# The last two graph layers: values made earlier, copied later, and unread matmuls between transposes

## Chip, cores and metric

One Trainium2 chip, all 8 cores. Each core works out one of the eight batches alone, with no exchange between cores. The metric is the device time in microseconds of the slowest core.

## What is computed

Four graph layers in a row, each behind a layer norm and a ReLU, each added to the running features `x` (1024 nodes, 64 features, float32). The change touches the last two, which are attention over a graph of 1024 x 1024 edges:

```python
h = jnp.maximum(_layernorm(x), 0.0)
h = h @ weight                                   # layer 2; layer 3: h @ W.T
e = leaky_relu((h @ a[:64])[:, :, None] + (h @ a[64:])[:, None, :], 0.2)
e = adj * e                                      # layer 2
e = jnp.where(adj > 0, e, -9e15)                 # layer 3
x = x + softmax(e, axis=-1) @ h + bias           # layer 2
x = x + elu(softmax(e, axis=-1) @ h)             # layer 3
```

## The kernel before, in words

Both layers are one class, `EdgeLayer`, used twice (`layer2`, `layer3`). The 1024 rows of the attention matrix are worked through in 8 tiles of 128 rows. Every engine has its own program, written out by hand in the order in which the engine shall do it; semaphores tie the programs together, and an instruction that waits holds up all that is behind it on its engine.

The head of a layer (`tensor`, lines 1405 to 1421) stands on TensorE: the normed features are transposed into `x_t` (L1391), copied to SBUF in two halves by ScalarE (L1633) and VectorE (L1539). Then come the values: `value_rows` (L1397) multiplies one tile of `x_t` by the weights, which gives 64 values and the two edge numbers of each node of the tile. `columns` (L1403) spreads the edge numbers of the other end over all partitions, half by half, into `ps_d`. Before, TensorE makes the value row of tile 0, both column products, then the value rows of tiles 1 to 3 and 4 to 7. VectorE copies the values to SBUF with `copy_values` (L1481) in three pieces: tile 0, tiles 1 to 3, tiles 4 to 7. The second and third copy stand behind the masking of tile 0.

Then for each tile i:

- ScalarE, `lean(i)` (L1605): the score, a leaky ReLU of `ps_d` with tile i's column of `values` as the bias. It waits for the copies (`v_copied`) at tiles 0, 1 and 4.
- VectorE, `edges(i)` (L1489 in layer 2, L1493 in layer 3): the mask, with the row's extreme as a by-product. In layer 2 GpSimd turns its sign (L1665).
- ScalarE, `exp(i)` (L1611): the exponential, with the row's sum. ScalarE's order is lean(0), then for each i lean(i+1), for some tiles half the untying of tile i-1, exp(i).
- TensorE, `turn_tile(i)` (L1429): 16 transposes into `turn`.
- `untie`: the transposed tile is copied from PSUM to SBUF, for the tiles 0, 2, 4, 6 and 7 half by ScalarE (L1616) and half by VectorE (L1500), for the others all by VectorE (L1504). There is one buffer for transposed tiles in PSUM, so `turn_tile(i)` waits for both halves of tile i-1.
- TensorE, `sum_piece` (L1444): for a pair of tiles, the product of the transposed weights with all values, in four steps. The pair of tiles 0 and 1 is summed behind the transposes of tiles 2 (two steps) and 3 (two steps).
- VectorE, `copy_sums` (L1515), which stands ahead of `edges(5)` and `edges(7)` in its order, then TensorE's `fold_piece` (L1455), then VectorE's `output`.

`keep_busy` (L1386) multiplies the unit matrix by a piece of the adjacency and writes what nobody reads: 128, 512 or, new, 256 columns. Before, it stands in the head only: a few times ahead of and between the transposes of the features, and three times with 512 columns behind the value rows. A float32 matmul appears in the trace as two passes, so eight passes of L1444 are four matmuls.

Of the kernel before, what the change touches and what calls it, by code (L numbers as in the profile page):

```python
# [12 lines left out]
P = 128  # L13
# [4 lines left out]
TPH = HALF // P  # L18
# [1283 lines left out]
class EdgeLayer:  # L1302
# [77 lines left out]
    def tensor(self, pe):  # L1380
        nc, halves, ident, ps_d, turn = self.nc, self.halves, self.ident, self.ps_d, self.turn
        PIECES, COLS, x_t, values, pt = self.PIECES, self.COLS, self.x_t, self.values, self.pt

        def keep_busy(to, times):
            for _ in range(times):
                nc.tensor.matmul(to, ident[:], self.pairs[:, 0, 0:to.shape[-1]], start=True, stop=True)  # L1386

        def turn_rows(q):
            pe.wait_ge(self.norm.normed, q + 1)
            for k in range(TPH * q, TPH * (q + 1)):  # L1390
                last = nc.tensor.transpose(ps_d[0:F, k * P:(k + 1) * P], self.hx[:, k, :], ident[:])  # L1391
            last.then_inc(self.xt_turned, 1)

        def value_rows(q, tiles):
            for k in tiles:
                rows = x_t[:, k * P:(k + 1) * P]
                last = nc.tensor.matmul(self.ps_z[q][:, k % TPH * COLS:(k % TPH + 1) * COLS], rows, self.w_all[:],  # L1397
                                        start=True, stop=True)
            last.then_inc(self.v_made, 1)

        def columns(q):
            pe.wait_ge(self.xt_copied[q], 1)
            nc.tensor.matmul(ps_d[:, halves[q]], self.w_d[:], x_t[:, halves[q]], start=True, stop=True)\  # L1403
                .then_inc(self.d_made, 1)

        keep_busy(turn[:, halves[0]], self.warm)
        keep_busy(turn[:, 0:P], 1)
        turn_rows(0)
        keep_busy(turn[:, 0:P], 2)
        turn_rows(1)  # L1410
        pe.wait_ge(self.w_ready, 3)
        keep_busy(turn[:, 0:P], 1)
        pe.wait_ge(self.xt_copied[0], 1)
        value_rows(0, (0,))
        columns(0)
        keep_busy(turn[:, 0:P], 1)
        columns(1)
        pe.wait_ge(self.v_copied, 1)
        value_rows(0, (1, 2, 3))
        value_rows(1, range(TPH, NT))  # L1420
        keep_busy(self.ps_out[1], 3)

        def turn_tile(i):
            pe.wait_ge(self.exped, i + 1)
            if i >= 1:
                pe.wait_ge(self.untied, 2 * i)
            for m in range(NT):
                for j, rows in enumerate((slice(0, F), slice(F, P))):
                    last = nc.tensor.transpose(turn[:, j * HALF + m * F:j * HALF + (m + 1) * F],  # L1429
                                               self.prob[i % 4][rows, m * P:(m + 1) * P], ident[rows, rows])  # L1430
                    if m == NT - 1:
                        last.then_inc(self.turned[j], 1)

        def sum_piece(n, steps):
            first, count = PIECES[n]
            for step in steps:
                if step == 0:
                    pe.wait_ge(self.untied, 2 * (first + count))
                    pe.wait_ge(self.v_copied, 3)
                    if n >= 2:  # L1440
                        pe.wait_ge(self.zs_copied, n - 1)
                for row in range(2):
                    m = 2 * step + row
                    last = nc.tensor.matmul(self.sums_of(n)[row * F:(row + 1) * F, :], values[:, m, 0:F],  # L1444
                                            pt[:, m, first * P:(first + count) * P], start=(m < 2),
                                            stop=(m >= NT - 2))
                if step == TPH - 1:
                    last.then_inc(self.summed, 1)

        def fold_piece(n):  # L1450
            pe.wait_ge(self.zs_copied, n + 1) if n < 3 else pe.wait_ge(self.zs_copied_late, n - 2)
            if n >= 2:
                pe.wait_ge(self.made, n - 1)
            for i in range(PIECES[n][1]):
                last = nc.tensor.matmul(self.ps_out[n % 2][:, i * F:(i + 1) * F], self.zs[n % 2][:, i * P:(i + 1) * P],  # L1455
                                        self.fold[:], start=True, stop=True)
            last.then_inc(self.folded, 1)

        for i in range(NT - 1):
            turn_tile(i)  # L1460
            if i in (4, 6):
                fold_piece(i // 2 - 2)
            if i in (2, 4):
                sum_piece(i // 2 - 1, (0, 1))
            if i in (3, 5):
                sum_piece(i // 2 - 1, (2, 3))
            if i == 6:
                sum_piece(2, range(TPH))
        turn_tile(NT - 1)
        sum_piece(3, range(TPH))  # L1470
        fold_piece(2)
        sum_piece(4, range(TPH))
        fold_piece(3)
        fold_piece(4)

    def vector(self, dve, following):
# [3 lines left out]
        def copy_values(q, first, count):  # L1480
            nc.vector.tensor_copy(self.values[:, first:first + count, :],  # L1481
                                  self.ps_z[q][:, first % TPH * COLS:(first % TPH + count) * COLS]
                                  .rearrange("p (k c) -> p k c", c=COLS)).then_inc(self.v_copied, 1)

        def edges(i):
            p, c = prob[i % 4][:], slice(i, i + 1)
            dve.wait_ge(self.leaned, i + 1)
            if weighted:
                nc.vector.tensor_tensor_reduce(out=p, in0=p, in1=self.pairs[:, i, :], scale=1.0, scalar=-3.0e38,  # L1489
                                               op0=ALU.mult, op1=ALU.max, accum_out=self.peak[:, c])\  # L1490
                    .then_inc(self.peaked, 1)
            else:
                nc.vector.tensor_tensor_reduce(out=p, in0=p, in1=self.mask[:, i, :], scale=-1.0, scalar=3.0e38,  # L1493
                                               op0=ALU.add, op1=ALU.min, accum_out=self.negmax[:, c])\
                    .then_inc(self.masked, 1)

        def untie(i):
            dve.wait_ge(self.turned[1], i + 1)
            if i in self.SPLIT:
                nc.vector.tensor_copy(self.half_of(i, 1), turn[:, self.halves[1]].rearrange("p (m n) -> p m n", n=F))\  # L1500
                    .then_inc(self.untied, 1)
            else:
                dve.wait_ge(self.turned[0], i + 1)
                nc.vector.tensor_copy(self.pt[:, :, i * P:(i + 1) * P].rearrange("p m (j n) -> p m j n", j=2),  # L1504
                                      turn[:].rearrange("p (j m n) -> p m j n", j=2, n=F)).then_inc(self.untied, 2)

        def invert(tiles, of):
            dve.wait_ge(self.exped, of)
            nc.vector.reciprocal(self.rowinv[:, tiles], self.rowsum[:, tiles]).then_inc(self.inverted, 1)
# [28 lines left out]
        dve.wait_ge(self.xt_turned, 2)  # L1538
        nc.vector.tensor_copy(self.x_t[:, self.halves[1]], self.ps_d[0:F, self.halves[1]]).then_inc(self.xt_copied[1], 1)  # L1539
        dve.wait_ge(self.v_made, 1)  # L1540
        copy_values(0, 0, 1)
        for i in range(NT):
            edges(i)
            if i == 0:
                dve.wait_ge(self.v_made, 2)
                copy_values(0, 1, 3)
                dve.wait_ge(self.v_made, 3)
                copy_values(1, TPH, TPH)
            else:
                untie(i - 1)  # L1550
            if i in (2, 4, 6):
                invert(slice(i - 2, i), i)
            if i in (4, 6):
                copy_sums(i // 2 - 2)
            if i in (5, 7):
                output(i // 2 - 2)
# [36 lines left out]
    def scalar(self, act, following):  # L1593
# [3 lines left out]
        def lean(i):  # L1597
            if i == 0:
                act.wait_ge(self.d_made, 2)
            if i in (0, 1, TPH):  # L1600
                act.wait_ge(self.v_copied, (0, 1, TPH).index(i) + 1)
            if i >= 4:
                for j in range(2):
                    act.wait_ge(self.turned[j], i - 3)
            fn(prob[i % 4][:], self.ps_d[:], ACT.Prelu, bias=self.values[:, i, F:F + 1], alpha=self.SLOPE)\  # L1605
                .then_inc(self.leaned, 1)
# [29 lines left out]
        for i in range(NT):  # L1636
            if i + 1 < NT:
                lean(i + 1)
            if i >= 1 and i - 1 in self.SPLIT:
                untie(i - 1)  # L1640
            exp(i)
# [100 lines left out]
```

## Time and profile before

| | us |
|---|---|
| device time, median of 3 runs | 454.58 |
| the runs | 454.27 to 474.25 |
| the profiled execution: time | 453.85 |
| the profiled execution: span of the slowest core (core 5) | 452.1 |
| spans of the eight cores | 449.0 to 452.1 |

Busy shares of the span on core 5: TensorE 86%, VectorE 70%, ScalarE 67%, GpSimd 36%. Layer 2's first score starts at 382.56 us of the span, layer 3's at 418.41. The times in the rows are microseconds from the span's start on that core. In the rows PE is TensorE, PEld its weight loads, DVE VectorE, ACT ScalarE, POOL GpSimd; L1605 is line 1605 of the kernel before. A busy time counts matmuls by modelled ends. The granted clock (PEclk) is 1.00 for 2.4 GHz and 0.50 for 1.2 GHz.

### The profile page before, as it was taken

Reading aid. Unit: us, or ns where it says so; the run is one execution under the profiler, and the core shown is the slowest. Engines: PE = TensorE matmul, PEld = TensorE weight load, DVE = VectorE, ACT = ScalarE, POOL = GpSimd, SP = SyncE. Lnnn points to the kernel's source line nnn. Section 1 sums busy time; section 2 is a strip of 40 time slices with the busy share of each in tenths; the row PEclk is TensorE's granted clock in tenths of the full one; section 3 lists DMA queues with packets and bytes.
Section 4 is the critical chain, followed back from the end, with each engine's and each line's share of the span. In section 5 each row is a group of like instructions: output and inputs, shape, how many; then the busy total and the mean of one; then the engine's idle time right before and its main releaser. Section 6 shows DMA issues by size and latency. Waiting matters only on the chain.

```text
span 452.1 us, 7855 instructions; the slowest of 8 cores (449.0 to 452.1 us)
## 1 busy us (share of the span) xinstructions
PE 390.9 (86%) x3058; PEld 196.1 (43%) x3058; DVE 315.0 (70%) x575; ACT 304.7 (67%) x471; POOL 164.4 (36%) x140
## 2 busy tenths in 40 slices
PE   7665899898995788999999999999997899689684
PEld 6563333333341244444444443444442456356453
DVE  4578788999937697666767675757631955775683
ACT  5363968999843597676858585858542846875883
POOL 3201677999942164333324243434310001000003
PEclk9858699999998899999999999999999999889888
DMA  5860000000000000000000000000000000000001
GB/s 145 252 117 2 1 1 0 0 0 1 0 3 1 0 1 1 1 1 1 2 1 0 1 2 1 0 1 1 1 2 0 2 1 0 1 1 1 1 2 23
DMA packets 9332, 6.56 MB, mean 15 GB/s; under 512 B 7120, under 2 KB 8272, under 8 KB 9296
## 3 DMA queue, kind: packets, MB, share of 16 engines
q1 hardware_dynamic: 9296, 6.07, 5.5%
q8 instruction: 24, 0.39, 0.3%
q14 instruction: 12, 0.10, 0.1%
HBM read 5.81 MB, written 0.26 MB: 13 GB/s over the span
## 4 chain that ended last, share of the span: by engine, by line
PE 43%; DVE 12%; ACT 7%; issue 5%; DVEq 0%; POOL 0%; ACTq 0%
PE bank L700 10%; PE bank L851 10%; DVE l_prob L645 5%; PE bank L673 5%; PE bank L712 3%; PE bank L1444 3%; DVE l_pt L692 2%; ACT l_prob L1605 2%; ACT l_prob L1611 2%; PE bank L1429 2%; PE bank L883 2%; PE bank L868 2%; ACT l_prob L652 1%; PE bank L844 1%; PE bank L1403 1%
## 5 line engine op out<-in xcount | busy, mean ns | idle before, releaser
L645 DVE CUSTOM_DVE_ANT_0 l_prob<-bank,mask 128x1024 f32<-128x1024 f32 x72 | 87.9, 1222 | 52.8 <-PE bank L851 51.9
L663 POOL TENSOR_SCALAR l_prob<-l_prob,l_rowinv 128x1024 f32<-128x1024 f32 x64 | 71.6, 1119 | 113.9 <-DVE l_rowinv L659 113.8
L652 ACT ACTIVATE l_prob<-l_prob,l_negmax 128x1024 f32<-128x1024 f32 x72 | 82.8, 1150 | 18.5 <-DVE l_negmax L645 18.5
L160 POOL TENSOR_TENSOR l_r<-l_r,l_ex 128x1024 f32<-128x1024 f32 x32 | 76.0, 2394 | 37.1 <-ACT l_ex L537 37.0
L851 PE MATMUL bank<-y,xt 64*128 64x512 f32 x256 | 71.0, 631 | 1.5 <-DVE y L989 1.0
L685 ACT ACTIVATE l_pt<-bank 128x512 f32<-128x512 f32 x72 | 43.0, 598 | 42.0 <-PE bank L673 41.4
L673 PEld LDWEIGHTS bank<-ident,l_prob 64*128 64x128 f32 x1152 | 46.5, 138 | 53.1 <-issue 45.4
L673 PE MATMUL bank<-ident,l_prob 64*128 64x64 f32 x1152 | 48.8, 224 | 9.3 <-DVE l_pt L692 8.6
L700 PE MATMUL bank<-l_pt,twin 128*64 128x512 f32 x224 | 56.6, 608 | 0.0
L692 DVE COPY l_pt<-bank 128x512 f32<-128x512 f32 x72 | 48.5, 673 | 7.8 <-PE bank L673 7.8
L531 ACT ACTIVATE l_r<-l_zc,l_nagg 128x1024 f32<-128x1024 f32 x32 | 36.6, 1145 | 15.8 <-DVE l_zc L371 15.8
L485 DVE TENSOR_TENSOR l_u<-l_r,l_ps_d 128x1024 f32<-128x1024 f32 x32 | 39.0, 1220 | 11.7 <-PE l_ps_d L177 9.3
L851 PEld LDWEIGHTS bank<-y,xt 64*128 64x128 f32 x256 | 20.3, 186 | 41.3 <-DVE l_negmax L645 25.7
L194 PE MATMUL l_ps_c<-l_u,fold 128*64 128x512 f32 x128 | 34.1, 611 | 0.0
L537 ACT ACTIVATE l_ex<-l_r 128x1024 f32<-128x1024 f32 x32 | 33.3, 1043 | 0.0
L177 PE MATMUL l_ps_d<-l_chl,l_sel 128*128 128x512 f32 x64 | 23.8, 454 | 5.4 <-DVE l_u L485 4.3
L177 PEld LDWEIGHTS l_ps_d<-l_chl,l_sel 128*128 128x128 f32 x64 | 9.8, 192 | 32.8 <-DVE l_u L485 26.3
L1429 PE MATMUL bank<-ident,l_prob 64*128 64x64 f32 x256 | 13.5, 257 | 11.0 <-ACT l_prob L1611 9.1
L1605 ACT ACTIVATE l_prob<-bank,layer_values 128x1024 f32<-128x1024 f32 x16 | 17.7, 1109 | 7.2 <-PE bank L1403 4.0
L371 DVE SCALAR_TENSOR_TENSOR l_zc<-l_h_t,l_agg,l_ps_a 128x1024 f32<-128x1024 f32 x16 | 20.4, 1276 | 0.1
L371 DVE SCALAR_TENSOR_TENSOR l_zc<-l_h_t,l_agg,l_ps_b 128x1024 f32<-128x1024 f32 x16 | 20.4, 1276 | 0.0
L1444 PE MATMUL bank<-l_pt,layer_values 128*64 128x256 f32 (+1 forms) x160 | 19.6, 384 | 0.0
(286 smaller groups left out, 549.2 us busy)
## 6 DMA issues: line engine op xcount, KB each, us to landing
pairs<-in_adj_dram SPq DMA_DIRECT2D x4, 1024.0 KB, 12.5
l_ww<-in_L_gnn_Wh_dram SPq DMA_DIRECT2D x2, 256.0 KB, 17.1
x<-in_x_dram SPq DMA_DIRECT2D x1, 256.0 KB, 3.0
l_r<-in_L_gnn_H_dram SPq DMA_DIRECT2D x1, 256.0 KB, 3.0
l_wo<-in_L_gnn_W_out_dram SPq DMA_DIRECT2D x1, 256.0 KB, 15.2
out_dram<-x SPq DMA_DIRECT2D x1, 192.0 KB, 2.3
l_w_in<-in_L_gnn_W_dram SPq DMA_DIRECT2D x2, 32.0 KB, 2.6
l_fcw<-in_L_gnn_fcW_dram SPq DMA_DIRECT2D x2, 32.0 KB, 5.4
```

What stands on the lines that cost most here:

```text
L160: nc.gpsimd.tensor_tensor(r[s % 4][:], r[s % 4][:], ex[s % 2][:], ALU.add).then_inc(S["t_done"], 1)
L371: stt(out=zc[s % 2][:], in0=h_t[:], scalar=agg2[:, s:s + 1], in1=(ps_a, ps_b)[s % 2][:], op0=ALU.subtract, op1=ALU.mult).then_inc(S["zc_do ...
L485: tt(u[n % 2][:], r[n % 4][:], ps_d[:], ALU.mult).then_inc(S["u_done"], 1)
L531: fn(r[s % 4][:], zc[s % 2][:], ACT.Relu, bias=nagg2[:, s:s + 1], scale=-1.0).then_inc(S["r_done"], 1)
L645: self.nc.vector.tensor_tensor_reduce(out=self.prob[i % 4][:], in0=score, in1=mask, scale=-1.0, scalar=3.0e38, op0=ALU.add, op1=ALU.min, a ...
L652: self.nc.scalar.activation(self.prob[i % 4][:], self.prob[i % 4][:], ACT.Exp, bias=self.negmax[:, c], scale=-1.0, accum_out=self.rowsum[: ...
L663: self.nc.gpsimd.tensor_scalar(self.prob[i % 4][:], self.prob[i % 4][:], self.rowinv[:, i % 4:i % 4 + 1], 1.0, ALU.mult, ALU.mult).then_in ...
L673: last = self.nc.tensor.transpose(self.ps_turn[j][:, m * F:(m + 1) * F], self.prob[i % 4][rows, m * P:(m + 1) * P], ident[rows, rows])
L685: self.nc.scalar.activation(self.part(u, i, 0), self.ps_turn[0][:].rearrange("p (m n) -> p m n", n=F), ACT.Copy).then_inc(self.untied[0], 1)
L692: self.nc.vector.tensor_copy(self.part(u, i, 1), self.ps_turn[1][:].rearrange("p (m n) -> p m n", n=F))\
L700: last = self.nc.tensor.matmul(self.ps_z[q * F:(q + 1) * F, :], values[m], self.pt[u % 2][:, m, q * HALF:(q + 1) * HALF], start=(m == 0), ...
L851: last = nc.tensor.matmul(slot(u, i)[:, halves[q]], rows[part, i * P:(i + 1) * P], columns[q][part, :], start=True, stop=True)
```

## The change

Four edits, all in `EdgeLayer`, so each counts twice. TensorE makes the value rows of tiles 0 and 1 ahead of the column products and those of tiles 2 and 3 behind them. VectorE copies tiles 0 and 1 together, tiles 2 and 3 behind the mask of tile 0, and tiles 4 to 7 behind the mask of tile 1 and ahead of the untying of tile 0. ScalarE's scores wait for these copies at tiles 0, 2 and 4. TensorE does one `keep_busy` behind the transposes of tiles 0 and 1 (512 columns) and of tiles 2 and 3 (256 columns), ahead of the sums there.

```diff
         pe.wait_ge(self.xt_copied[0], 1)
-        value_rows(0, (0,))
+        value_rows(0, (0, 1))
         columns(0)
         keep_busy(turn[:, 0:P], 1)
         columns(1)
         pe.wait_ge(self.v_copied, 1)
-        value_rows(0, (1, 2, 3))
+        value_rows(0, (2, 3))
         value_rows(1, range(TPH, NT))
         keep_busy(self.ps_out[1], 3)
...
         for i in range(NT - 1):
             turn_tile(i)
+            if i < 2:
+                keep_busy(self.ps_out[1], 1)
+            if i in (2, 3):
+                keep_busy(self.ps_out[1][:, 0:2 * P], 1)
             if i in (4, 6):
                 fold_piece(i // 2 - 2)
...
         dve.wait_ge(self.v_made, 1)
-        copy_values(0, 0, 1)
+        copy_values(0, 0, 2)
         for i in range(NT):
             edges(i)
             if i == 0:
                 dve.wait_ge(self.v_made, 2)
-                copy_values(0, 1, 3)
+                copy_values(0, 2, 2)
+            if i == 1:
                 dve.wait_ge(self.v_made, 3)
                 copy_values(1, TPH, TPH)
-            else:
+            if i >= 1:
                 untie(i - 1)
...
-            if i in (0, 1, TPH):
-                act.wait_ge(self.v_copied, (0, 1, TPH).index(i) + 1)
+            if i in (0, 2, TPH):
+                act.wait_ge(self.v_copied, (0, 2, TPH).index(i) + 1)
```

TensorE's order from the first transposed tile of layer 2 to the second pair of sum steps, before (-) and now (+); the names in brackets are output and inputs, `bank` is PSUM, `l_prob` a tile of exponentials, `pairs` the adjacency:

```order
-L1429 MATMUL bank<-ident,l_prob 128x64 x48
-L1444 MATMUL bank<-l_pt,layer_values 64x256 x4
-L1429 MATMUL bank<-ident,l_prob 128x64 x16
+L1429 MATMUL bank<-ident,l_prob 128x64 x16
+L1386 MATMUL bank<-pairs,ident 128x512
+L1429 MATMUL bank<-ident,l_prob 128x64 x16
+L1386 MATMUL bank<-pairs,ident 128x512
+L1429 MATMUL bank<-ident,l_prob 128x64 x16
+L1386 MATMUL bank<-pairs,ident 128x256
+L1444 MATMUL bank<-l_pt,layer_values 64x256 x4
+L1429 MATMUL bank<-ident,l_prob 128x64 x16
+L1386 MATMUL bank<-pairs,ident 128x256
```

Behind each of the first four groups of 16 transposes stands one matmul from the adjacency; the order is otherwise the same.

VectorE's order at the head of layer 2, before:

```order
L1481 COPY layer_values<-bank 128x66
L1489 ISA l_prob,layer_peak<-l_prob,pairs 128x1024
L1489 ISA layer_peak 128x1
L1481 COPY layer_values<-bank 128x198
L1481 COPY layer_values<-bank 128x264
L1489 ISA l_prob,layer_peak<-l_prob,pairs 128x1024
```

and now, where the same lines have the numbers 1485 and 1493:

```order
L1485 COPY layer_values<-bank 128x132
L1493 ISA l_prob,layer_peak<-l_prob,pairs 128x1024
L1493 ISA layer_peak 128x1
L1485 COPY layer_values<-bank 128x132
L1493 ISA l_prob,layer_peak<-l_prob,pairs 128x1024
L1493 ISA layer_peak 128x1
L1485 COPY layer_values<-bank 128x264
L1504 COPY l_pt<-bank 128x8x64
```

One tile's 66 columns went from the second copy into the first, and the third copy went from ahead of the second mask to behind it. The order of layer 3 changes in the same way.

## Rows read from the trace of the kernel before

**Rows 1.** The page's first line.

```profile
span 452.1 us, 7855 instructions; the slowest of 8 cores (449.0 to 452.1 us)
```

**Rows 2.** Chain that ended last, layer 2 of core 5: start us, us, what.

```profile
382.56 1.12 ACT l_prob L1605
...
383.71 1.23 DVE l_prob L1489
...
384.94 0.29 DVE layer_values L1481
...
385.25 1.11 ACT l_prob L1605
386.37 1.13 ACT l_prob L1611 x2
387.50 1.00 ACT l_prob L1605
388.50 0.49 ACT l_pt L1616
...
393.50 1.90 PE bank L1444 x8
...
396.45 1.93 PE bank L1444 x8
...
398.40 0.42 DVE layer_zs L1515
...
399.88 0.09 DVE layer_peak L1489
...
400.27 0.02 ACT l_prob L1611
```

**Rows 3.** Stretches of core 5: length, then PE, PEld, DVE, ACT, POOL busy; clock.

```profile
388.40:391.70 3.30, 0.71 (x16) 0.57 (x16) 2.45 (x4) 3.30 (x6) 0.19 (x1) 1.00 0.03 5
422.60:425.90 3.30, 0.76 (x17) 0.57 (x16) 2.60 (x4) 3.30 (x7) 0.00 (x0) 1.00 0.00 0
391.80:398.50 6.70, 6.12 (x52) 3.65 (x54) 4.86 (x10) 6.31 (x10) 0.38 (x2) 0.50 0.00 0
426.00:432.60 6.60, 5.08 (x56) 3.58 (x56) 4.26 (x8) 5.94 (x9) 0.00 (x0) 0.50 0.00 0
401.00:404.00 3.00, 1.94 (x31) 1.30 (x33) 2.68 (x6) 2.65 (x5) 0.19 (x1) 1.00 0.00 0
```

**Rows 4.** The same view, two stretches of core 4.

```profile
378.30:381.60 3.30, 3.30 (x18) 2.03 (x17) 0.09 (x1) 1.54 (x3) 0.00 (x0) 1.00 0.00 0
...
388.70:391.90 3.20, 1.50 (x34) 1.33 (x36) 2.45 (x5) 3.20 (x7) 0.19 (x1) 1.00 0.02 5
```

**Rows 5.** The same view, core 0 in layer 2 and core 7 in layer 3.

```profile
386.00:400.00 14.00, 9.67 (x108) 6.18 (x108) 10.61 (x21) 12.43 (x19) 0.95 (x5) 0.76 0.00 1
...
421.00:434.00 13.00, 8.60 (x112) 5.74 (x114) 10.48 (x21) 12.65 (x20) 0.00 (x0) 0.87 0.00 1
```

**Rows 6.** Timeline, layer 2 of core 5: start us, us, instructions, idle before and releaser.

```profile
382.37 1.67 PE L1397 MATMUL bank<-layer_w_all,layer_x_t 64*128 64x66 f32 x14
...
383.96 2.84 PE L1386 MATMUL bank<-pairs,ident 128*128 128x512 f32 x6
...
386.27 1.14 ACT L1611 ACTIVATE l_prob<-l_prob,layer_negmax 128x1024 f32<-128x1024 f32 x1
...
387.55 0.71 PE L1429 MATMUL bank<-ident,l_prob 64*128 64x64 f32 x16 [0.74 <-ACT l_prob L1611]
...
392.38 1.11 PE L1429 MATMUL bank<-ident,l_prob 64*128 64x64 f32 x16 [1.50 <-ACT l_prob L1611]
...
399.62 1.08 PE L1444 MATMUL bank<-l_pt,layer_values 128*64 128x256 f32 x8
```

**Rows 7.** Timeline, layer 3 of core 5.

```profile
419.81 2.84 PE L1386 MATMUL bank<-pairs,ident 128*128 128x512 f32 x6
...
422.11 1.14 ACT L1611 ACTIVATE l_prob<-l_prob,layer_negmax 128x1024 f32<-128x1024 f32 x1
...
435.63 1.15 ACT L1611 ACTIVATE l_prob<-l_prob,layer_negmax 128x1024 f32<-128x1024 f32 x1
```

## The prediction

> **What bounds the kernel now.** I read the span first [rows 1]: 452.1 us on the slowest core in an execution of 453.85 us, so 1.75 us lie around the span. That execution is 0.73 us under the median of the runs, 454.58. The change touches the last two layers only, about 380 to 452 us, so everything below comes from that stretch of core 5.
>
> The chain of waits [rows 2] shows how such a layer starts. ScalarE scores tile 0 (L1605) at 382.56, VectorE masks it (L1489), VectorE then copies values (L1481), and only behind that copy, at 385.25, does ScalarE score tile 1. A chain that goes DVE, DVE, ACT with a copy between is a wait on the copy and not on the mask. From there the chain stays on ScalarE, which shows its pace: 1.13 for an exponential, 1.00 for a score, 0.49 for a half copy of a transposed tile. Then the chain leaves ScalarE: TensorE's sums (L1444) take 1.90 and 1.93, VectorE copies them out at 398.40, masks tile 5, and the exponential of tile 5 can start only at 400.27.
>
> Why the sums are late is read from the stretches [rows 3]. From 388.40 to 391.70 TensorE worked 0.71 of 3.30 us, and from 391.80 to 398.50 its granted clock was 0.50, that is 1.2 GHz. Layer 3 repeats it: 0.76 of 3.30 us, then 0.50 from 426.00 to 432.60. The other cores lose it too: of 16 rows, two for each of eight cores, the first and the last are shown, with mean clocks of 0.76 and 0.87 [rows 5]. The price of the low clock is in the timeline: sixteen transposes take 0.71 at 387.55 and 1.11 at 392.38, eight passes of sums 1.08 at 399.62 against the 1.90 above [rows 2, 6].
>
> **The change part by part.** I replay layer 2 of core 5 with these durations.
>
> *A value row moved ahead of the columns.* Fourteen value passes take 1.67 us [rows 6], a tile is two of them: 0.24. TensorE is without a gap there, so the score of tile 0 moves from 382.56 to 382.80. At the least this is nothing, at the most 0.24, and I take 0.24. The row is saved again behind the columns, so the three unread products still start near 383.96 and end near 386.80 (2.84 long).
>
> *The score of tile 1 no longer waits for the second copy.* It follows tile 0 at once, while VectorE masks tile 0 from 383.95 to 385.18 (1.15 behind the score, 1.23 long). From the end of a mask to the exponential layer 2 needs 0.30 us, by way of GpSimd (399.97 to 400.27 in rows 2). So the exponential of tile 0 starts at 385.48, not 386.27 [rows 6]: 0.8 earlier. What is late next is ScalarE itself: 1.13 + 1.00 + 0.49 puts the exponential of tile 1 at 388.1, and 1.13 + 1.00 that of tile 2 at 390.2.
>
> *The copy of the last four tiles' values moved behind the mask of tile 1.* The nearest row is a copy of 256 columns, 0.42 [rows 2]. The mask of tile 1 now follows tiles 2 and 3's copy (about 0.3) and ends near 386.7, the copy near 387.1. Behind it VectorE's queue holds the untying of tile 0, whose transposes start 1.28 behind the exponential (386.27 to 387.55 in rows 6) and are done near 387.5: cover 0.4, cost nothing. If that cover were gone, the untying and with it the second tile's transposes would be later by what is missing. Tile 4's score, which waits for this copy, is not due before 391.
>
> *Unread products behind four tiles' transposes.* Three of 512 columns take 2.84, so one takes 0.95 and one of 256 columns 0.47 at the full clock. Tile 0's transposes run from 386.8 to 387.5, the product to 388.5; tile 1's exponential lets its transposes start at 389.4, so 0.9 is spare. Tile 1's product ends at 391.05, and tile 2 comes at 391.6 (VectorE has to untie tile 1 first): 0.5 spare. These two are hidden. TensorE then works 1.66 us in each round of some 2.6, where it worked 0.71.
>
> *What the clock does.* Core 5 worked 1.94 of 3.00 us from 401.00 to 404.00 and kept 1.00 [rows 3]; core 4 worked 1.50 of 3.20 from 388.70 to 391.90, in mostly transposes, and lost the clock [rows 4]. The new rounds (1.66 of 2.6, 64%) lie at the first of these; the poorest part of them, 388.5 to 391.8, holds 0.71 + 0.95 + 0.2, or 1.86 of 3.3 us: above the stretch that fell, but not by much. I take it that the clock holds.
>
> The Trainium skill speaks against that (TensorE: Matmul & The Clock Gate, section Part 4: PE-mode transpose): a transpose does not count as busy for the clock in the way other matmuls do. By that only the products would count, the clock would fall as before, and the sum would be that of the first rival. Core 4's stretch agrees with it as well as with plain busy time, so no row here decides.
>
> *The sum in layer 2.* Tile 2: transposes 391.6 to 392.3, product to 392.8, sums to 393.85 (1.08). ScalarE's half copy of it ends near 392.9, the exponential of tile 3 starts there, its transposes at 394.25: 0.71 + 0.47 + 1.08 end at 396.5. Here the small product is paid, 0.47, since the copy of the sums waits for it; the first one still has 0.4 to spare. The copy starts at 396.55 against 398.40, and all behind it moves along: the exponential of tile 5 from 400.27 to 398.4. Gain 1.85, of it 0.8 from the head and 1.05 from the clock.
>
> *Layer 3.* There is no step on GpSimd, so the exponential of tile 0 comes at 421.05 against 422.11 [rows 7]. But the unread products start at 419.81 and take 2.84, to 422.65, and tile 0's transposes were due at 422.33: 0.3 is lost, and 0.8 is left at tile 1. Then as above: tile 2's transposes at 427.4, tile 3's at 430.0, its sums done at 432.2, their copy at 432.25. A mask (from 0.33 behind that copy's start, 1.23 long) gives the exponential of tile 5 at 433.85 against 435.63: gain 1.8.
>
> Sum for core 5: 1.85 + 1.8, near 3.6. The profiled execution would take 453.85 - 3.6 = 450.25; as a median of runs 454.58 - 3.6 = 451.0.
>
> **The rivals.**
>
> *The clock falls all the same (slower).* For it: the transposes of core 4's stretch, and core 4 once fell behind 3.30 busy of 3.30 us [rows 4], column products and value rows on 64 rows, which busy time alone does not explain. Against it: the 1.94 of 3.00. Then the products are a load at 1.2 GHz on TensorE's path: in layer 2 from 391.6 on 1.11 + 0.95 + 1.93, twice, ends near 399.6 against 398.4, 1.2 later; in layer 3 from 427.4 the same eight microseconds end at 435.4 against some 433.7, or at 434.2 if the clock comes back at 432.7: 0.2 to 1.7 later. With 1.2 and the middle, 0.95, that is 2.15 more: 456.7. It decides when tile 2's transposes take 1.1 instead of 0.7.
>
> *The clock falls in one layer, or on some cores.* The fall comes at another place on each core (the two means of rows 5), and the slowest core sets the time. One layer lost: -1.8 + 1.1, so 0.7 under now: 453.9.
>
> *Only the head's gain stays.* From 391.80 to 398.50 ScalarE is busy 6.31 of 6.70 us [rows 3]: an engine that full leaves a faster TensorE little to give. Against it: the chain leaves ScalarE at 393.50 and comes back at 400.27 by way of the sums. Then 0.8 in each layer stays: 453.0.
>
> *The wait only moves.* If the score of tile 2, which now waits for the copy of tiles 2 and 3, came too late, the head would gain nothing; that copy is due at 385.5 and the score at 386.6, so I give it no share of its own.
>
> **How the numbers follow.** The forecast, 451.0, has 0.66; the clock falling everywhere 0.10; in part 0.12; the head alone 0.12. Around the forecast I allow 1.4 below (a layer whose small product is hidden too, twice 0.47, and the value row free, 0.24, on each layer). Above, the range takes in the head alone and part of the partial fall: 449.6 to 454.4 leaves out less than 0.2. Two per cent, about what a measurement of this kernel can tell from no change, is 9.1 us; no case reaches 445.5 or 463.7. So faster 0.02, same 0.95, slower 0.03.
>
> **What would show it.** In the profile after: the score of tile 1 starts directly behind tile 0's in both layers; TensorE's clock reads 1.00 from 386 to 434; tile 2's and 3's transposes take 0.7; in layer 2 the copy of the first sums stands 13.75 us behind the layer's first score (396.55 less 382.80) instead of 15.84 (398.40 less 382.56). Wrong would be a stretch at 0.50 in either layer, the first transposes delayed by more than 0.3, or an exponential of tile 0 that is not 0.8 us earlier.

## The result, and the profile after

The changed kernel is faster by a little: ratio to the kernel before 0.9931, 95% interval 0.9907 to 0.9955 (medians of 20 runs each: 452.47 and 454.87 us; the ratio leaves disturbed runs out, the medians do not). Of 454.6 us that is 3.1 us, between 2.0 and 4.2, so it lies within the two per cent that the prediction calls the same. The forecast was 3.6.

The time of the slowest core also holds what the first two layers do: in the two profiled executions the cores reach layer 2 by 2 and 3 us apart. So the change is better read as the length of the two layers it touches, from the start of layer 2's first feature transpose to the end of layer 3's last addition. For the slowest core of the kernel before (core 5) that is 378.05 to 447.97 + 0.29, or 70.21 us:

```profile
378.05 0.63 PE L1391 MATMUL bank<-ident,hx 128*64 128x128 f32 x4
...
447.97 0.29 DVE L1580 TENSOR_TENSOR x<-x,layer_new 128x128 f32<-128x128 f32 x1
```

The profiled execution of the changed kernel took 450.72 us. Its slowest core is core 1, and the page's first line answers to [rows 1]:

```profile
span 448.9 us, 7887 instructions; the slowest of 8 cores (446.1 to 448.9 us)
```

Core 1 enters layer 2 at 378.39, within 0.34 us of core 5 above, so times of the two can be laid side by side. In the timeline of core 1 (start us, us, what) the two scores of tiles 0 and 1 are now one merged row of two; the copy of 264 columns, the unread products and the last addition are there too (L1610, L1485 and L1585 are the old L1605, L1481 and L1580):

```profile
378.39 0.63 PE L1391 MATMUL bank<-ident,hx 128*64 128x128 f32 x4
...
383.13 2.12 ACT L1610 ACTIVATE l_prob<-bank,layer_values 128x1024 f32<-128x1024 f32 x2 [1.97 <-PE bank L1403]
...
386.80 0.42 DVE L1485 COPY layer_values<-bank 128x264 f32<-128x264 f32 x1
...
387.13 0.71 PE L1429 MATMUL bank<-ident,l_prob 64*128 64x64 f32 x16
...
387.77 1.12 PE L1386 MATMUL bank<-pairs,ident 128*128 128x512 f32 x2
387.91 0.69 DVE L1504 COPY l_pt<-bank 128x512 f32<-128x512 f32 x1 [0.68 <-PE bank L1429]
...
389.74 0.71 PE L1429 MATMUL bank<-ident,l_prob 64*128 64x64 f32 x16 [0.85 <-ACT l_prob L1616]
...
391.96 0.71 PE L1429 MATMUL bank<-ident,l_prob 64*128 64x64 f32 x16 [0.45 <-ACT l_prob L1616]
...
392.60 0.70 PE L1386 MATMUL bank<-pairs,ident 128*128 128x256 f32 x2
...
393.23 1.08 PE L1444 MATMUL bank<-l_pt,layer_values 128*64 128x256 f32 x8
...
444.80 0.29 DVE L1585 TENSOR_TENSOR x<-x,layer_new 128x128 f32<-128x128 f32 x1
```

The length is 445.09 - 378.39 = 66.70 us, and it is 66.68 to 66.70 on all eight cores, where before it was 69.25 to 70.23. The transposes of tile 2 (391.96) take 0.71 where they took 1.11 [rows 6].

The chain of waits (start us, us, what) answers to [rows 2]. Between the first score and the first exponential there is no copy any more, only the mask and GpSimd; further down the chain leaves ScalarE as before, but through transposes, the small product and sums at the high clock:

```profile
383.13 1.12 ACT l_prob L1610
...
384.28 1.23 DVE l_prob L1493
...
385.61 0.20 POOL layer_negmax L1670
...
385.83 1.24 ACT l_prob L1616 x2
...
394.61 0.71 PE bank L1429 x16
395.33 0.63 PE bank L1386 x2
395.96 1.04 PE bank L1444 x8
...
397.02 0.42 DVE layer_zs L1519
...
398.67 0.20 POOL layer_negmax L1670
...
398.89 0.02 ACT l_prob L1616
```

The stretches of [rows 3], 0.34 us later since core 1 is, in layer 2, and stretches of the same kind in layer 3, which core 1 enters 1.40 us earlier (length; then PE, PEld, DVE, ACT, POOL busy; clock). In layer 2 TensorE is busy for 2.00 of 3.30 us where it was 0.71, and the clock behind is 1.00 where it was 0.50; in layer 3 it is 2.54 of 3.30 and 1.00.

```profile
388.74:392.04 3.30, 2.00 (x21) 0.98 (x22) 2.45 (x5) 3.30 (x6) 0.19 (x1) 1.00 0.02 5
392.14:398.84 6.70, 6.40 (x80) 4.11 (x77) 5.74 (x11) 6.10 (x9) 0.55 (x3) 1.00 0.00 0
...
422.00:425.30 3.30, 2.54 (x20) 0.99 (x20) 2.54 (x4) 3.30 (x5) 0.00 (x0) 1.00 0.00 0
425.40:432.00 6.60, 5.97 (x75) 3.87 (x74) 5.76 (x11) 6.60 (x11) 0.00 (x0) 1.00 0.00 1
```

The other seven cores read 1.00 as well from 376 to 436 us.

### The profile page after: what moved, and what is told of

It is laid out like the page before. It is cut to its first block, busy times and chain, and to the rows that moved or that the text cites. A ratio compares the mean times of both kernels' runs of the same rounds, so it can differ in the third digit from the quotient of the medians.

```text
span 448.9 us, 7887 instructions; the slowest of 8 cores (446.1 to 448.9 us)
## 1 busy us (share of the span) xinstructions
PE 397.3 (89%) x3074; PEld 198.5 (44%) x3074; DVE 314.8 (70%) x575; ACT 304.7 (68%) x471; POOL 164.5 (37%) x140
## 4 chain that ended last, share of the span: by engine, by line
PE 44%; DVE 11%; ACT 7%; issue 5%; DVEq 0%; POOL 0%
PE bank L700 11%; PE bank L851 10%; DVE l_prob L645 5%; PE bank L673 5%; PE bank L712 3%; ACT l_prob L1616 2%; DVE l_pt L692 2%; PE bank L1444 2%; PE bank L883 2%; PE bank L868 2%; ACT l_prob L1610 2%; PE bank L1386 1%; ACT l_prob L652 1%; PE bank L1429 1%; PE bank L844 1%
## 5 line engine op out<-in xcount | busy, mean ns | idle before, releaser
L851 PE MATMUL bank<-y,xt 64*128 64x512 f32 x256 | 72.4, 645 | 1.2 <-DVE y L989 1.0
L673 PE MATMUL bank<-ident,l_prob 64*128 64x64 f32 x1152 | 48.8, 224 | 9.0 <-DVE l_pt L692 8.6
L1386 PE MATMUL bank<-pairs,ident 128*128 128x512 f32 (+2 forms) x60 | 22.0, 481 | 0.0
L1610 ACT ACTIVATE l_prob<-bank,layer_values 128x1024 f32<-128x1024 f32 x16 | 17.5, 1107 | 4.5 <-PE bank L1403 4.5
L1616 ACT ACTIVATE l_prob<-l_prob,layer_negmax 128x1024 f32<-128x1024 f32 x16 | 18.3, 1146 | 2.4 <-POOL layer_negmax L1670 1.6
```

The lines of the kernel that those rows point to most:

```text
L673: last = self.nc.tensor.transpose(self.ps_turn[j][:, m * F:(m + 1) * F], self.prob[i % 4][rows, m * P:(m + 1) * P], ident[rows, rows])
L851: last = nc.tensor.matmul(slot(u, i)[:, halves[q]], rows[part, i * P:(i + 1) * P], columns[q][part, :], start=True, stop=True)
```

## The experiments

Each kernel was profiled on all cores; where a ratio stands, it was timed too. "Tiles" counts the layers, of 16 (two on each of eight cores), in which the clock fell to 0.50 behind the first transposed tile, "head" those in which it fell before that, about 5 to 7 us behind the layer's first feature transpose; one layer of the kernel before stands in both columns. Lengths come from rows of two decimals and hold within 0.01.

| kernel | length of both layers, us, least to most of 8 cores | tiles | head | ratio to before (95%) |
|---|---|---|---|---|
| before | 69.25 to 70.23 | 16 | 1 | |
| changed | 66.68 to 66.70 | 0 | 0 | 0.9931 (0.9907 to 0.9955) |
| head alone | 67.06 to 68.42 | 16 | 0 | 0.9957 (0.9921 to 0.9993) |
| products alone | 68.37 to 69.16 | 0 | 2 | 0.9987 (0.9955 to 1.0019) |
| no small products | 65.95 to 67.53 | 0 | 2 | 0.9922 (0.9890 to 0.9955) |
| transposes as products | 66.61 to 66.67 | 0 | 0 | |
| half products | 66.68 to 68.25 | 1 | 1 | |
| double products | 67.24 to 67.30 | 0 | 0 | |
| row between columns | 65.45 to 67.12 | 0 | 4 | |
| last version | 64.57 to 64.62 | 0 | 0 | 0.9919 (0.9884 to 0.9955) |
| last version, both behind | 64.58 to 66.18 | 0 | 5 | |
| last version again | 64.57 to 64.63 | 0 | 0 | |

### Head alone and products alone

Head alone is the changed kernel without its products:

```diff
-            if i < 2:
-                keep_busy(self.ps_out[1], 1)
-            if i in (2, 3):
-                keep_busy(self.ps_out[1][:, 0:2 * P], 1)
```

> Head alone: the value rows and copies as in the changed kernel, no unread products behind the transposes. The two layers' length, from layer 2's first feature transpose to layer 3's last addition, was 70.2 us on core 5 before and is 66.7 on every core now. My theory (head and clock are two separate gains): the exponential of tile 0 stays 0.8 us earlier in layer 2 and 1.05 in layer 3, the clock falls to 0.50 in both layers on every core, and the length is 68.6 (68.0 to 69.0). Rival (the low clock costs nothing, ScalarE's pace hides it): length 66.7 with the clock down all the same.

Products alone is the kernel before with these four lines.

> Unread products alone: the kernel before with the unread products behind the four tiles' transposes. My theory: the clock stays at 1.00 in both layers on every core, the exponential of tile 0 is where it was (3.7 us behind the first score), and the length of the two layers is 68.2 (67.8 to 68.6) instead of 70.2. Rival (low clock hidden): 70.2, no gain.

Head alone on core 5: 68.36 us, with the exponential of tile 0 where the changed kernel has it and the clock low, as the stretch of that core shows:

```profile
391.00:397.50 6.50, 5.56 (x48) 3.43 (x48) 5.12 (x9) 6.25 (x10) 0.38 (x2) 0.50 0.00 0
```

Products alone on core 5: 68.40 us, the clock at 1.00. From 70.21 that is 1.85 for the head and 1.81 for the products, 3.66 together; both together gave 3.52. So the two gains are separate and nearly add up, and the rival that ScalarE's pace hides the low clock is out: without the products the layers are up to 1.7 us longer. The expectation of head alone missed on three cores, which took 67.06: there the clock fell at another place in the rounds and came back sooner, so the low clock cost only 0.4. What the products are worth therefore depends on where the fall lies; the cores that take longest in these layers gain most. Two layers of products alone lost the clock already in the head, which was not expected, and took 0.75 us more each. In device time products alone is not told from the kernel before (0.9987, the interval holds 1); its gain is read from the profiles.

### Without the small products

```diff
-            if i in (2, 3):
-                keep_busy(self.ps_out[1][:, 0:2 * P], 1)
```

> The changed kernel without the two products of 256 columns behind tiles 2 and 3. My theory: with sums there, TensorE stays busy enough and the clock holds at 1.00; the sums end 0.5 us earlier, but the copy of them then waits for the untying of tile 3, so only about 0.15 us a layer is gained: length 66.4 (66.2 to 66.6). Rival (the small products are what carries the clock over tiles 2 and 3): the clock falls on some cores, and these take 67 to 68.

The clock held behind the tiles in all 16 layers, so the small products are not needed. On the six cores without a fall in the head the length was 65.95 to 66.01, a gain of 0.7 and not 0.3. The copy of the first sums now starts 18.28 us behind the first feature transpose in layer 2, where the untying of tile 3 ends, instead of 18.63: the wait that I named is there, but the small products had cost more than I took (below).

### What counts as work for the clock

```diff
-                keep_busy(self.ps_out[1], 1)
+                unread_transposes(8)
             if i in (2, 3):
-                keep_busy(self.ps_out[1][:, 0:2 * P], 1)
+                unread_transposes(4)
+        def unread_transposes(times):
+            for t in range(times):
+                m = t % TPH
+                nc.tensor.transpose(self.ps_out[1][:, m * P:(m + 1) * P], self.pairs[:, 0, m * P:(m + 1) * P], ident[:])
```

> The changed kernel with the unread products replaced by unread transposes of the adjacency, 8 of 128 columns in place of 512 columns, 4 in place of 256, about the same time on TensorE. My theory (any busy time on TensorE keeps the clock): 1.00 in both layers, length 66.7 within 0.3. Rival (a transpose does not count, as the Trainium skill has it in TensorE: Matmul & The Clock Gate, Part 4: PE-mode transpose): the clock falls to 0.50 in both layers on every core, length 69 or more.

The stretches from 376 to 436 us of the first and the last core:

```profile
376.00:436.00 60.00, 53.33 (x522) 36.11 (x522) 43.62 (x94) 47.13 (x75) 1.99 (x9) 1.00 0.01 1
...
376.00:436.00 60.00, 53.46 (x528) 36.35 (x529) 43.45 (x93) 47.45 (x73) 1.52 (x8) 1.00 0.01 1
```

A clock of 1.00 and the length of the changed kernel, with unread transposes alone in the gaps, where head alone, with nothing in them, lost the clock in all 16 layers: here a transpose counts. Where the Trainium skill (TensorE: Matmul & The Clock Gate, Part 4: PE-mode transpose) has it that a transpose does not count as busy in the same way, this run differs, and the run decides for these float32 transposes on all 128 rows.

Then the products cut to half:

```diff
             if i < 2:
-                keep_busy(self.ps_out[1], 1)
+                keep_busy(self.ps_out[1][:, 0:2 * P], 1)
```

> The changed kernel with the products behind tiles 0 and 1 cut from 512 to 256 columns. TensorE then works 1.2 us in a round of 2.6 instead of 1.66; the poorest 3.3 us hold 1.4, under the 1.50 of 3.20 that lost the clock before. My theory (busy time decides): the clock falls in layer 2 on those cores where that poorest part is met, some of the eight, and these take about 1 us more than 66.7; the others stay at 66.7. Rival (any product in the gap suffices): 1.00 and 66.7 on all cores.

One core of eight lost the clock behind the tiles: core 3 in layer 2, at 390.6, which made its layers 1.2 us longer. The same view, two stretches of core 3, and then the stretch of core 0 at the same place of its rounds:

```profile
387.20:390.50 3.30, 1.34 (x18) 0.87 (x18) 2.45 (x6) 3.30 (x7) 0.19 (x1) 1.00 0.02 5
390.70:393.90 3.20, 3.20 (x24) 2.05 (x26) 2.83 (x5) 2.96 (x5) 0.38 (x2) 0.50 0.00 0
...
388.00:391.30 3.30, 1.34 (x18) 0.87 (x18) 2.45 (x5) 3.30 (x7) 0.19 (x1) 1.00 0.03 5
```

Both did 1.34 of 3.30 us there; core 3 lost the clock behind it, core 0 did not. So the expectation held for the clock, one core of eight, and the fill cannot be halved without that. What differs between two cores with the same rounds is not in these rows; it stays open. Nor is busy time alone shown to decide: all 16 layers of this kernel have such a stretch of 1.34 of 3.30 us and 15 kept the clock, while core 4 of the kernel before lost it behind 1.50 of 3.20 [rows 4]. The other fall of this run, on core 1, was in the head.

### How much cover the products have

```diff
             if i < 2:
-                keep_busy(self.ps_out[1], 1)
+                keep_busy(self.ps_out[1], 2)
```

> The changed kernel with two products of 512 columns instead of one behind tiles 0 and 1 each. By the cover that I worked out (0.9 us behind tile 0, 0.5 behind tile 1), the first is just hidden and the second makes tile 2's transposes and all behind them 0.4 later in each layer: length 67.5 (67.2 to 67.8) at a clock of 1.00. Rival (there is more cover, TensorE is off the path there): 66.7. Rival (the matmuls behind them wait longer than their modelled time): 68.5 or more.

The length was 67.24 to 67.30 at a clock of 1.00: 0.6 more where 0.8 was expected, of it 0.20 in layer 2 and 0.36 in layer 3. TensorE's timeline on the slowest core, 4, in layer 2, which it enters at 378.34:

```profile
387.71 1.98 PE L1386 MATMUL bank<-pairs,ident 128*128 128x512 f32 x4
389.69 0.71 PE L1429 MATMUL bank<-ident,l_prob 64*128 64x64 f32 x16
390.32 1.98 PE L1386 MATMUL bank<-pairs,ident 128*128 128x512 f32 x4
392.24 0.71 PE L1429 MATMUL bank<-ident,l_prob 64*128 64x64 f32 x16
```

Tile 1's transposes start 11.35 us behind the first feature transpose (389.69 less 378.34), as in the changed kernel: the first pair of products is just hidden. Tile 2's start at 13.90 instead of 13.57 (391.96 less 378.39), 0.33 late: the second pair is not. In layer 2 only 0.20 of that goes on, since the exponential of tile 3 waits for GpSimd anyway and has some 0.1 to spare; layer 3, without that step, pays all of it.

### Tile 1's value row between the columns, and the last version

```diff
-        value_rows(0, (0, 1))
+        value_rows(0, (0,), done=False)
         columns(0)
-        keep_busy(turn[:, 0:P], 1)
+        value_rows(0, (1,))
         columns(1)
```

`done=False` leaves out the semaphore, so that it counts once for the two rows as before.

> The changed kernel with tile 1's value row not ahead of the two column products but between them, in the place of the unread product of 128 columns that stands there. My theory: the first score comes 0.24 + 0.25 earlier in each layer, 4.25 behind the first feature transpose instead of 4.74, and the length goes from 66.7 to 65.8, a little less than twice 0.5 since the three unread products of the head still end when they did. Rival (the column products wait for the second half of the features, not for TensorE): 66.2 or more. The head then holds column products and value rows only, on 64 rows; if these count less for the clock than their time, as the head's falls in three of the profiles suggest, one or two cores lose the clock in the head and take 1.5 more.

The first score came 4.13 us behind the first feature transpose in layer 2 instead of 4.74 (expected 4.25), and the four cores without a fall took 65.45 to 65.52, 1.2 less than the changed kernel where 0.9 was expected. The other four, not one or two, lost the clock once each in the head and took 1.6 more.

The last version has this, has no small products, and moves one of the head's three unread products ahead of the value rows of tiles 2 to 7 and drops another:

```diff
         columns(1)
+        keep_busy(self.ps_out[1], 1)
         pe.wait_ge(self.v_copied, 1)
         value_rows(0, (2, 3))
         value_rows(1, range(TPH, NT))
-        keep_busy(self.ps_out[1], 3)
+        keep_busy(self.ps_out[1], 1)
```

> All that gained so far, together: tile 1's value row between the column products, no products of 256 columns, and of the three unread products of the head one moved ahead of the value rows of tiles 2 to 7, one left behind them, one dropped. My theory: length 64.8 (64.5 to 65.2) on every core, without a fall of the clock in the head since 128 rows work in the middle of it; ratio to the kernel before 0.988. Rival (dropping the head's third product lets the clock fall ahead of tile 0): some cores 1 to 2 us longer. Rival (the head's gain is lost at tile 0, where VectorE's mask sets the pace): 65.9, as without the small products.

64.57 to 64.62 us on every core, no fall in any head: 2.1 less than the changed kernel and 5.6 less than core 5 before. In time its interval overlaps that of the changed kernel; that it is the better one is read from the profiles, and the ratio (expected 0.988) does not show it by itself. The ratio is worth 3.7 us (2.0 to 5.3), less than the 5.6 of core 5's length; where the rest goes was not followed up.

Does the moved product keep the clock, or was it luck? The next kernel differs from the last version in one place only, both products behind the value rows:

```diff
         columns(1)
-        keep_busy(self.ps_out[1], 1)
         pe.wait_ge(self.v_copied, 1)
         value_rows(0, (2, 3))
         value_rows(1, range(TPH, NT))
-        keep_busy(self.ps_out[1], 1)
+        keep_busy(self.ps_out[1], 2)
```

> The last version with both unread products of 512 columns behind the value rows, none ahead of them: the only difference to it is the place of one product. My theory (column products and value rows, on 64 rows, do not carry the clock for the time they take): the clock falls in the head of a few of the 16 layers (2 to 6), some 6 us behind the layer's first feature transpose, and each fall makes its layer 1.5 longer; layers without one are as long as before, 32.6 and 32.0. Rival (the falls come by chance, not from what stands in the head): as many as in the last version, 0 or 1.

> The last version once more, unchanged, beside the one above on the same chip: again no fall of the clock in any of the 16 heads, length 64.6 on all cores. If one or more heads lose the clock, the moved product only lowers the odds.

Five heads of 16 lost the clock with both products behind, and again none of 16 with one ahead. The falls cost 0.7 to 0.9 us each, less than the 1.5 expected, perhaps since one product less stands between the head and tile 0; that was not tried by itself. Core 3 with both behind, two stretches of the head:

```profile
378.40:381.70 3.30, 3.30 (x20) 2.26 (x19) 0.55 (x3) 1.93 (x4) 0.00 (x0) 1.00 0.00 0
381.90:385.10 3.20, 3.20 (x4) 0.81 (x3) 2.66 (x6) 2.62 (x4) 0.38 (x2) 0.50 0.00 0
```

and what TensorE did there (timeline): columns, value row, columns, value rows, with not one matmul on 128 rows from 378.28 to 381.65, where four passes then take 3.68 us:

```profile
378.28 1.07 PE L1404 MATMUL bank<-layer_x_t,layer_w_d 64*128 64x512 f32 x2
379.20 0.33 PE L1397 MATMUL bank<-layer_w_all,layer_x_t 64*128 64x66 f32 x2
379.37 1.07 PE L1404 MATMUL bank<-layer_x_t,layer_w_d 64*128 64x512 f32 x2
380.28 1.45 PE L1397 MATMUL bank<-layer_w_all,layer_x_t 64*128 64x66 f32 x12
381.65 3.68 PE L1386 MATMUL bank<-pairs,ident 128*128 128x512 f32 x4
```

The last version's second run, core 3, the same place: busy just as long, with a product on 128 rows in the middle, and the clock stays:

```profile
377.60:380.90 3.30, 3.30 (x11) 1.30 (x11) 0.55 (x3) 1.93 (x4) 0.00 (x0) 1.00 0.00 0
381.10:384.30 3.20, 2.76 (x28) 1.84 (x27) 2.70 (x6) 2.62 (x4) 0.38 (x2) 1.00 0.00 0
```

```profile
378.60 1.07 PE L1404 MATMUL bank<-layer_x_t,layer_w_d 64*128 64x512 f32 x2
379.60 1.12 PE L1386 MATMUL bank<-pairs,ident 128*128 128x512 f32 x2
380.66 1.55 PE L1397 MATMUL bank<-layer_w_all,layer_x_t 64*128 64x66 f32 x12
```

Over all profiles the heads divide by what stands in them: 0 falls of 32 with the moved product, 3 of 96 with the changed kernel's head, 3 of 32 with the head before, 9 of 32 without any product of 128 rows from the first columns to the end of the value rows.

## Why the prediction was right

*The head.* Right in both layers, by the rows of [rows 6, 7] and those above. The value row cost 0.23 (first score at 4.74 instead of 4.51 us behind the first feature transpose), the exponential of tile 0 came 0.78 earlier in layer 2 and 1.06 in layer 3 (forecast 0.8 and 1.06), and at tile 1 of layer 3, where the head's unread products are in the way, 0.89 was left (forecast 0.8). Layer 3 in the timeline, core 5 before and core 1 after:

```profile
413.39 0.63 PE L1391 MATMUL bank<-ident,hx 128*64 128x128 f32 x4
...
424.72 1.15 ACT L1611 ACTIVATE l_prob<-l_prob,layer_negmax 128x1024 f32<-128x1024 f32 x1
```

```profile
411.99 0.63 PE L1391 MATMUL bank<-ident,hx 128*64 128x128 f32 x4
...
419.65 1.15 ACT L1616 ACTIVATE l_prob<-l_prob,layer_negmax 128x1024 f32<-128x1024 f32 x1 [0.29 <-DVE layer_negmax L1497]
...
422.43 1.14 ACT L1616 ACTIVATE l_prob<-l_prob,layer_negmax 128x1024 f32<-128x1024 f32 x1
...
432.45 1.15 ACT L1616 ACTIVATE l_prob<-l_prob,layer_negmax 128x1024 f32<-128x1024 f32 x1 [0.37 <-DVE layer_negmax L1497]
```

*The copies.* Hidden as said: the third copy runs from 386.80 for 0.42 us, and the untying of tile 0, which it might have delayed, starts at 387.91, behind the transposes (387.13 for 0.71). The cover is 0.7 where I had 0.4.

*The clock.* It stayed at 1.00 through the tiles of all 16 layers of the profile, and did so with products or with transposes in the gaps. The forecast came true, but the comparison of busy times behind it is not shown to be the reason: half products kept the clock in 15 of 16 layers with less busy time than the stretch that lost it before, and heads lost it at 3.30 of 3.30 us. The tile transposes use 64 of the 128 rows (64*128 in the rows) and the fill uses all 128 (128*128), so whether the fill works by its time or by its rows was not separated. Nor is the clock safe in the head: kernels with the changed kernel's head lost it there in 3 of 96 layers, at 1.6 us each. The first rival (the clock falls all the same) and the second (in one layer, or on some cores) did not happen in the profiled run; the third (only the head's gain stays) fell to the comparison of head alone with the changed kernel, 68.36 to 66.69 on core 5.

*The sum.* For core 5 the layers became 3.52 us shorter; the forecast was near 3.6. By layers, the exponential of tile 5 came 1.72 earlier in layer 2 (forecast 1.85) and 1.78 in layer 3 (1.8). The copy of the first sums stands 13.89 us behind the first score in layer 2 (397.02 less 383.13), where 13.75 was forecast. The term that was mis-sized is the small product behind tile 3: I took 0.47, a half of the modelled 0.95; in the chain of the changed kernel it stands with 0.63 (395.33), and the copy of the first sums came 1.72 earlier (18.63 instead of 20.35 behind the first feature transpose) and not 1.85. The kernel without small products found 0.35 a layer there, until the untying of tile 3 became the wait, as I had it.

The total is closer than its parts. The forecast gives 1.6 to the head and some 2.0 to the clock; on core 5 head alone gained 1.85, and the products on top of it 1.67 (68.36 to 66.69). The two misses have opposite signs, and 0.3 of the second is the small product in two layers. The clock fell at another place of the rounds in head alone than in the kernel before, so this split is not a sharp one.

One price of the rivals holds a slip: with its own 433.7, the sums at 434.2 to 435.4 are 0.5 to 1.7 late and not 0.2 to 1.7, which puts the clock falling all the same at 456.9 instead of 456.7. Nothing else rests on it.

*The cover.* I had 0.9 spare behind tile 0 and 0.5 behind tile 1. The idle times of TensorE ahead of the transposes of tiles 1 and 2 are 0.85 (389.74) and 0.45 (391.96), and doubled products agree within 0.1: the first pair delayed nothing, the second tile 2 by 0.33.

*The measured time.* 3.1 us, with its interval of 2.0 to 4.2, agrees with the forecast 3.6 and with the 3.5 of core 5, and cannot tell them apart. The slowest core is picked among eight that the earlier layers leave 2 to 3 us apart in the two profiles.

## What to carry to other kernels

An engine that waits a lot can still set the time through its clock: look at the granted clock of a stretch before calling its idle time free, and try filling the gaps with work that nobody reads where the gap is longer than that work. Keep the fill off the steps that somebody waits for: the small products, of which the one behind tile 3 stands on the path to the sums, cost 0.35 us a layer and were not needed for the clock. A copy that one consumer needs in part belongs in pieces, in the order in which the pieces are awaited.

## What the runs showed of the hardware

TensorE lost its clock, from 2.4 to 1.2 GHz, also where it was busy without a gap: 3.30 of 3.30 us ahead of the fall at 381.8 (both products behind, core 3). All 15 falls of this kind (column "head" of the table) came behind column products and value rows, which use 64 of the 128 rows; with one product of 512 columns on 128 rows among them there was none in 32 layers. Six of the 15 had a product of 128 columns on 128 rows among them. That it is the rows, and not something else about these matmuls, was not tried by itself. The busy times are by modelled ends.
